# Evicting keys and values of each attention head on ScalarE alone instead of on ScalarE and VectorE in turn

## The edit

In the set-up of each head the odd evictions move from VectorE to ScalarE, which now does all of them, in order. The odd ones count on the same semaphore as before.

```diff
                 for k2, ins in enumerate(ins2):
                     S['prep'].n += 1
                     eb.em('tensor', lambda e, ins=ins: ins(e).then_inc(S['prep'].h, 1))
+                eb.wait('scalar', S['prep'], S['prep'].n)
                 if idx % 2 == 0:
-                    eb.wait('scalar', S['prep'], S['prep'].n)
                     S['kvev'].n += 1
                     eb.em('scalar', lambda e, eva=eva: eva(e).then_inc(S['kvev'].h, 1))
                 else:
-                    eb.wait('vector', S['prep'], S['prep'].n)
                     S['qpj'].n += 1
-                    eb.em('vector', lambda e, evd=evd: evd(e).then_inc(S['qpj'].h, 1))
+                    eb.em('scalar', lambda e, eva=eva: eva(e).then_inc(S['qpj'].h, 1))
```

## The computation

```python
xn = _layernorm(x)                                   # x: [4, 4096, 1024]
x = x + attn(xn) + ffn(xn)

# attn: 8 heads of 256, keys and values through a latent of 64
q = xn @ Wq.T;  kv_latent = xn @ Wkv_down.T
k = kv_latent @ Wk_up.T;  v = kv_latent @ Wv_up.T
out = softmax(q @ k.T / 16) @ v  @ Wo.T              # per head, then joined

# ffn: every operand is quantized to FP4 (E2M1) in blocks of 16 and back
h = silu(fp4_linear(xn, w_gate)) * fp4_linear(xn, w_up)
return fp4_linear(h, w_down)
```

## The kernel as it stood

| | |
|---|---|
| time, 2 runs | 4031.88 and 4178.27 us, median 4105.07 us |
| the profiled execution | 4009.81 us, span of its slowest core 4008.2 us |
| busy TensorE / VectorE / ScalarE, whole span | 2550.3 / 2547.2 / 1186.6 us |
| attention stage, 900 to 2570 us: TensorE / VectorE / ScalarE | 1352.3 / 1133.6 / 798.6 us of 1670 us |
| granted TensorE clock in that stretch | 0.86 of full speed |

### One profiled run, no edit

The page is one execution under the profiler, slowest core; times in us unless marked ns, Lnnn a source line. Parts: engine busy times, 40 slices in busy tenths (PEclk is TensorE's granted clock), DMA queues, the critical chain, the costliest instruction groups (busy, mean ns, idle before and its releaser), DMA issues. The chain is left out here.

```text
span 4008.2 us, 36156 instructions; the slowest of 8 cores (3986.1 to 4008.2 us)
## 1 busy us (share of the span) xinstructions
PE 2550.3 (64%) x9848; PEld 957.1 (24%) x9848; DVE 2547.2 (64%) x4009; ACT 1186.6 (30%) x1835; POOL 105.7 (3%) x199
## 2 busy tenths in 40 slices
PE   1111239208969697896969789695875576555756
PEld 1111214002212122221212222121332233222332
DVE  7788840575867768486765757542318858368485
ACT  1111213005535354553535455351002212022121
POOL 0000000000000000000000000000000000000000
PEclk9999999557969798896979889696787687776877
DMA  1111221010100001010100101006150020720302
GB/s 32 39 37 40 79 42 22 0 33 13 36 22 30 30 24 38 16 36 22 35 23 23 36 15 35 15 19 100 71 169 10 0 84 0 138 33 0 84 1 74
DMA packets 126529, 156.29 MB, mean 39 GB/s; under 512 B 77824, under 2 KB 88320, under 8 KB 124288
## 3 DMA queue, kind: packets, MB, share of 16 engines
q1 hardware_dynamic: 41056, 110.25, 9.2%
q10 hardware_dynamic: 69312, 17.31, 2.9%
q0 software_dynamic: 15968, 26.42, 2.7%
HBM read 98.89 MB, written 46.66 MB: 36 GB/s over the span
## 5 line engine op out<-in xcount | busy, mean ns | idle before, releaser
L765 ACT ACTIVATE pbuf<-psA,negB_col 128x512 bf16<-128x512 f32 x512 | 352.0, 687 | 348.4 <-PE psA L751 348.4
L765 ACT ACTIVATE pbuf<-psB,negB_col 128x512 bf16<-128x512 f32 x512 | 351.5, 687 | 284.4 <-PE psB L751 283.5
L781 PE MATMUL psD<-pbuf,V_h 128*128 128x512 bf16 x1024 | 304.4, 379 | 27.5 <-ACT pbuf L765 27.5
L781 PE MATMUL psC<-pbuf,V_h 128*128 128x512 bf16 x1024 | 308.4, 383 | 17.9 <-ACT pbuf L765 17.8
L751 PE MATMUL psA<-qT_all,kT_h 128*128 128x512 bf16 x1024 | 316.0, 391 | 0.4 <-DVEq L723 0.4
L751 PE MATMUL psB<-qT_all,kT_h 128*128 128x512 bf16 x1024 | 313.7, 388 | 0.0
L212 DVE TENSOR_REDUCE pbm<-wbuf 128x32 f32<-128x512 f32 (+1 forms) x136 | 91.2, 670 | 344.2 <-DMA WdqN<-wqout 138.0
L781 PE MATMUL psE<-pbuf,V_h 128*1 128x512 bf16 x512 | 194.9, 381 | 0.0
L781 PE MATMUL psF<-pbuf,V_h 128*1 128x512 bf16 x512 | 193.0, 377 | 0.0
L1079 PE MATMUL psC<-hqT_b,wdq_b 128*128 128x512 bf16 x704 | 163.9, 396 | 16.6 <-DVE obuf L1092 13.3
L342 PE MATMUL psA<-ident_t,xq_f 128*128 128x128 f32 x64 | 17.4, 427 | 241.1 <-DVE xq_f L254 241.1
(11 more groups left out here) (216 smaller groups left out, 4712.4 us busy)
## 6 DMA issues: line engine op xcount, KB each, us to landing
xbuf<-x_tok SPq DMA_DIRECT2D x16, 1024.0 KB, 6.4
rbuf<-resid_scr SPq DMA_DIRECT2D x32, 512.0 KB, 6.3
wbuf<-Wg SPq DMA_DIRECT2D x44, 256.0 KB, 2.9
wbuf<-Wu SPq DMA_DIRECT2D x44, 256.0 KB, 2.8
wbuf<-Wd SPq DMA_DIRECT2D x40, 256.0 KB, 2.7
xt_buf<-xT_own SPq DMA_DIRECT2D x8, 1024.0 KB, 7.0
resid_scr<-rstage SPq DMA_DIRECT2D x8, 1024.0 KB, 4.7
resid_scr<-obuf SPq DMA_DIRECT2D x16, 512.0 KB, 3.9
```

Source lines behind the costliest of these rows:

```text
L765: eb.em('scalar', lambda e, cglob=cglob, pb=pb: e.activation(out=pbuf[:, cglob % 2, :], in_=pb[:, :], func=AF.Exp, bias=negB_col[:], scale ...
L781: ins = (lambda e, kc=kc, cg=cg, lo=lo, hi=hi, dstp=dstp, dsl=dsl: e.matmul(dstp[dsl, 0:512], V_h[:, kc, lo:hi], pbuf[:, cg % 2, :], start ...
```

## Expected

Head set-ups were taken as a TensorE-ScalarE chain broken by late VectorE. Boundaries falling from 56.5 to 42.1 us gain 101 us over seven, less 5 at the first: net 96, from 4010 to 4032 to 3925 us, range 3875 to 4000.

## Timing with the edit

Run time went down by 3.0%.

The changed kernel takes 3899.21 us (median) against 4011.54 us before. The ratio of the undisturbed runs is 0.9704, with a 95% interval of 0.9678 to 0.973: 3.0% faster.

The account below looks back on a forecast made before the run.

Parts of the forecast that it names:

- That TensorE and ScalarE would run through the wait, with VectorE's maxima not holding them: Head set-up: VectorE gates only eight maxima; four banks let four groups run ahead; VectorE free near 22 us, before 27.
- The feared case: Head set-up: VectorE's maxima hold all groups as the copies did; eight heads lose 4 to 5 us each, near 4065 us.
- The price on ScalarE: Head set-up: one more ScalarE eviction per pair; groups grow from 3.42 to 3.91 us; first head loses about 5 us.
- The sum, 96 us: All eight head set-ups: 14.4 us gained seven times, 101 us, less about 5 us at the first head.
- The mis-sized term: Average head boundary before the change, taken as 56.5 us, forecast to fall to 42.1 us.
- That nothing later gives it back: After the set-ups: the net 96 us stays gained, since the quantization units shift with the heads.

## Looking back

### Why the prediction was right

**The main cause** is the place of VectorE's key copies in its queue. Before the change TensorE stood 151.2 us, in seven of eight head set-ups, until VectorE had finished two leftover quantization units of the head before and copied the first keys out of their banks. With ScalarE evicting alone that wait is gone, the seven set-ups fell from 58.2 to 41.6 us each, and the eight together from 445.2 to 333.4 us: 111.8 of the 116.6 us that the profiled span lost. That it is the place in the queue, and not VectorE's load or ScalarE's speed, is shown by a kernel that left every eviction where it was and only moved VectorE's units away from the end of each head: its set-ups took 37.5 us each and it ran in 3860 to 3866 us, faster than the changed kernel's 3899.21. With the units and the evictions both moved the time was that of the change alone (3897 us). With only the value evictions moved, so that the key copies still blocked, it was 4038.53 us, slower than before. Why the two units were left over is shown by a kernel that left evictions and units where they were and only sent each block's softmax sums from ScalarE's queue instead of GpSimd's, where the units' stores had stood behind that send: the seven set-ups took 36.6 us each and it ran in 3891.66 us.

The Trainium skill states in "PSUM — Partial Sum Buffer", section "Engine vs sequencer instructions", that the queues of ScalarE, VectorE and GpSimd are strictly first in, first out. The trace agrees: before the change VectorE's first key copy starts at 1367.67 us, right behind the last instruction of a unit, though TensorE had filled that bank by 1344.3. The rows, TensorE's first and then VectorE's:

```profile
1343.95 0.37 PE L634 MATMUL psB<-kvT_b,wkuh 64*128 64x512 bf16 x1
...
1367.06 0.69 DVE L254 TENSOR_TENSOR wqout<-PL3pC,pscale 128x512 bf16<-128x512 f32 x1
1367.67 0.68 DVE L639 CAST kT_h<-psB 128x512 bf16<-128x512 f32 x1
```

**That TensorE and ScalarE would run through the wait, with VectorE's maxima not holding them:** right. VectorE still reached its first maximum 23.5 us after the first key matmul (forecast: near 22), and the fifth group's sums, the first that need a bank back, came at 26.4 us (forecast: near 27). The margin is small, 2 to 3 us. The feared case, in which the maxima hold all groups and the time ends near 4065 us, did not come about; four banks were enough. (Its own terms, eight times 4 to 5 us on the 4021 us that the forecast started from, add up to 4053 to 4061 us.)

**The price on ScalarE:** right. Groups went from 3.42 to 3.90 us apart (forecast 3.91), the set-up took 41.6 us (forecast 42.1), and the first head, which had no wait to lose, went from 37.5 to 42.3 us (forecast: about 5 us longer).

**The sum, 96 us, was 16 us short of the set-ups' 111.8 us.** The mis-sized term is the set-up before the change. It was counted from the start of TensorE's wait, 56.5 us on average, while the set-up after was counted from the first key matmul. But five key matmuls run before the wait; from the first of them the seven set-ups took 58.2 us, 1.7 us more. Seven times 1.7 us make 12 us, and the set-up after was 0.5 us shorter than forecast (its first sums came at 10.8 us, not 11.2), another 3.5 us. The remaining 4.8 us of the span's gain lie outside the set-ups, no more than such rests differ between the kernels compared here (3558.2 to 3567.1 us where nothing outside the set-ups was touched). The forecast of 3925 us, also counted from 4021 us, 9.5 us above the measured 4011.54 us of before, ended 26 us too high; 3899.21 us lies in the range of 3875 to 4000 us.

**That nothing later gives it back:** right. Outside the set-ups the span took 3563.0 us before and 3558.2 after.

### What to carry to other kernels

When an engine waits for a copy, look at what stood ahead of that copy in its engine's queue before judging the copy itself: moving it to the other engine here gained 112 us in the set-ups, while letting the first engine arrive on time gained 145 us with no copy moved. Half a remedy counts only if it removes the first block in the chain (moving the key evictions alone gained 98 us in the set-ups, the value evictions alone lost 30 us). And count both versions of a stretch from the same instruction.

### What the runs showed of the hardware beyond the forecast

- One late transfer in a queue holds up an engine that has nothing to do with it: before the change GpSimd's send of the softmax sums waited 688.8 us in total for its row, at 23 of the 28 issues up to 2570 us, and through the stores behind it and VectorE's two output buffers it fixed VectorE's lateness at two units per head. Sent from ScalarE instead, each send took 0.52 us of ScalarE at a point where TensorE waits for it.
- The same 128x512 eviction takes 0.69 us on VectorE and 0.59 us on ScalarE. The first two key evictions of a head start 0.60 us apart on VectorE; on ScalarE sixteen in a row start 0.48 us apart, and there the recorded duration grows to 0.77 us. The Trainium skill gives, in "VectorE: DVE Perf Modes", section "The TRN2 errata — SBUF-src ops pay a fixed extra latency per instruction", 120 + N cycles at 0.96 GHz for VectorE and 172 + N at 1.2 GHz for ScalarE, for reads from PSUM with N elements per partition and no faster mode; for N = 512 that is an estimate of 0.66 and 0.57 us. The trace bears this out to 5% for an eviction that stands alone. ScalarE's advantage is real but decided nothing: split between the two engines, with VectorE on time, the set-up is 4 us shorter than on ScalarE alone.
